# Three rounded-part products for the experts' second matrix

### What is the reference?

```python
def _L0_ffn_ref(hidden_states, combine_weights, top_idx, W1, b1, W2, b2):
    ...
    x = hidden_states.reshape(-1, d)                # 512 tokens used here, 256 channels
    tok = top_idx.T                                 # 8 experts, 512 list entries each
    gathered = x[tok]
    h = jax.nn.gelu(jnp.einsum('ecd,edf->ecf', gathered, W1) + b1[:, None, :])
    out_e = jnp.einsum('ecf,efd->ecd', h, W2) + b2[:, None, :]
    e_ids = jnp.arange(tok.shape[0])[:, None]
    w = combine_weights[tok, e_ids]
    weighted = (out_e * w[..., None]).reshape(-1, d)
    out = jnp.zeros_like(x).at[tok.reshape(-1)].add(weighted)
    ...
x = x + _L0_ffn_ref(_layernorm(x, axis=-1), ...)    # FF = 1024
```

### What does the change do?

ScalarE copies the second matrix of the next expert into rounded parts (fp32r), four tiles of 128x512, and GpSimd subtracts them from the original for the remainders; these tiles lie where the state-space block's tensors were. Gelu is written to PSUM, beside its input in the same bank. From there VectorE copies the rounded part and subtracts for the remainder. The second product becomes three products for each hidden tile: rounded by rounded, rounded by remainder, remainder by rounded. The weight of the slot is applied by ScalarE while it rounds the output from PSUM, and by VectorE within the subtraction. Rounds after the first, which only lists longer than 128 would need, keep the float32 product. Some semaphores of earlier stages are shared, to free the numbers. The core of the diff:

```diff
+        PARTS = FT // 2
+        over = ExitStack()
+        w2_hi = [[sb(over, f"w2_hi{i}_{n}", [P, 2 * C], F32R) for n in range(PARTS)] for i in range(2)]
+        w2_lo = [[sb(over, f"w2_lo{i}_{n}", [P, 2 * C], F32R) for n in range(PARTS)] for i in range(2)]
+        over.close()
...
         hid = sb(mam, "hid", [P, FT, P])
+        hid_hi = sb(mam, "hid_hi", [P, FT, P], F32R)
+        hid_lo = sb(mam, "hid_lo", [P, FT, P], F32R)
         coef_slot = sb(mam, "coef_slot", [P, E])
-        o_s = sb(mam, "o_s", [P, C])
         o_hi = sb(mam, "o_hi", [P, C], F32R)
...
+            def weight_lows():
+
+                for e in range(E):
+                    src = w2[e % RING][:].rearrange("p f c -> p (f c)")
+                    if e >= 2:
+                        pool.wait_ge(f_o, e - 1)
+                    for n in range(PARTS):
+                        pool.wait_ge(f_wh, PARTS * e + n + 1)
+                        pool.tensor_tensor(w2_lo[e % 2][n][:], src[:, n * 2 * C:(n + 1) * 2 * C],
+                                           w2_hi[e % 2][n][:].bitcast(F32), ALU.subtract).then_inc(f_ws, 1)
+
+            weight_lows()
...
                         e = E * r + RING * q + i
-
+                        for f in range(FT if isinstance(r, int) else 0):
+                            dve.wait_ge(f_he, FT * e + f + 1)
+                            made = psum[:, f % 4, P:2 * P]
+                            dve.tensor_copy(hid_hi[:, f, :], made).then_inc(f_hh, 1)
+                            dve.wait_ge(f_hh, FT * e + f + 1)
+                            dve.tensor_tensor(hid_lo[:, f, :], made, hid_hi[:, f, :].bitcast(F32),
+                                              ALU.subtract).then_inc(f_hs, 1)
                         dve.wait_ge(f_o, e + 1)
-                        dve.tensor_scalar(o_s[:], psum[:, 4 + i % 2, 0:C], coef_slot[:, RING * q + i:RING * q + i + 1], None,
-                                          ALU.mult).then_inc(f_os, 1)
                         dve.wait_ge(f_oh, e + 1)
-                        dve.tensor_tensor(o_lo[:], o_s[:], o_hi[:].bitcast(F32), ALU.subtract).then_inc(f_ol, 1)
+                        dve.scalar_tensor_tensor(out=o_lo[:], in0=psum[:, 4 + i % 2, 0:C],
+                                                 scalar=coef_slot[:, RING * q + i:RING * q + i + 1],
+                                                 in1=o_hi[:].bitcast(F32), op0=ALU.mult, op1=ALU.subtract)\
+                            .then_inc(f_ol, 1)
...
+            def weight_highs(e, first, final):
+
+                act.wait_ge(ld_e[e % RING], 32 * (e // RING + 1))
+                if e >= 2:
+                    act.wait_ge(f_o, e - 1)
+                src = w2[e % RING][:].rearrange("p f c -> p (f c)")
+                for n in range(first, final):
+                    act.activation(w2_hi[e % 2][n][:], src[:, n * 2 * C:(n + 1) * 2 * C], ACT.Copy).then_inc(f_wh, 1)
...
-                    act.activation(warm_out[:], a_neg[:, 0, 0:1], ACT.Gelu_apprx_tanh)
+                    act.activation(warm_out[:], ident[:, 0:1], ACT.Gelu_apprx_tanh)
                     for i in range(RING):
                         e = E * r + RING * q + i
                         for f in range(FT):
                             act.wait_ge(f_h, FT * e + f + 1)
-                            act.activation(hid[:, f, :], psum[:, f % 4, 0:P], ACT.Gelu_apprx_tanh,
+                            where = psum[:, f % 4, P:2 * P] if isinstance(r, int) else hid[:, f, :]
+                            act.activation(where, psum[:, f % 4, 0:P], ACT.Gelu_apprx_tanh,
                                            bias=b1_t[:, FT * (RING * q + i) + f:FT * (RING * q + i) + f + 1]).then_inc(f_he, 1)
-                        act.wait_ge(f_os, e + 1)
-                        act.activation(o_hi[:], o_s[:], ACT.Copy).then_inc(f_oh, 1)
+                        if isinstance(r, int) and e + 1 < E:
+                            weight_highs(e + 1, 0, PARTS)
+                        if e == 0 if isinstance(r, int) else i == q == 0:
+                            act.wait_ge(f_cse, r + 1)
+                        act.wait_ge(f_o, e + 1)
+                        act.activation(o_hi[:], psum[:, 4 + i % 2, 0:C], ACT.Copy,
+                                       scale=coef_slot[:, RING * q + i:RING * q + i + 1]).then_inc(f_oh, 1)
 
             longest = longest_list(act)
             for t in range(TT):
+                if t == INLINE:
+                    act.wait_ge(v_yo, INLINE + 1)
+                    weight_highs(0, 0, PARTS // 2)
                 act.wait_ge(f_ln, t + 1)
                 act.activation(f_hi[:, t, :], f_nat[t], ACT.Copy).then_inc(f_hi_done, 1)
+            weight_highs(0, PARTS // 2, PARTS)
...
                         pe.wait_ge(ld_e[i], 32 * (EG * r + q + 1))
                         for f in range(FT):
                             if f >= 4:
-                                pe.wait_ge(f_he, FT * e + f - 3)
+                                pe.wait_ge(f_hs if isinstance(r, int) else f_he, FT * e + f - 3)
                             for k in range(CK):
                                 last = pe.matmul(psum[:, f % 4, 0:P], w1[i][:, k, f * P:(f + 1) * P],
                                                  xg_t[:, k, RING * q + i, :],
@@ -2150,12 +2196,23 @@
                             last.then_inc(f_h, 1)
                         if i > 0:
                             to_tokens(q, i - 1)
-                        pe.wait_ge(f_he, FT * (e + 1))
+                        if not isinstance(r, int):
+                            pe.wait_ge(f_he, FT * (e + 1))
                         if i == 0:
                             pe.wait_ge(f_cse, r + 1)
                         for f in range(FT):
-                            last = pe.matmul(psum[:, 4 + i % 2, 0:C], hid[:, f, :], w2[i][:, f, :],
-                                             start=(f == 0), stop=(f == FT - 1))
+                            where = psum[:, 4 + i % 2, 0:C]
+                            if not isinstance(r, int):
+                                last = pe.matmul(where, hid[:, f, :], w2[i][:, f, :], start=(f == 0), stop=(f == FT - 1))
+                                continue
+                            pe.wait_ge(f_hs, FT * e + f + 1)
+                            if f % 2 == 0:
+                                pe.wait_ge(f_ws, PARTS * e + f // 2 + 1)
+                            cols = slice(f % 2 * C, (f % 2 + 1) * C)
+                            for w, x_ in ((hid_hi, w2_hi), (hid_hi, w2_lo), (hid_lo, w2_hi)):
+                                last = pe.matmul(where, w[:, f, :], x_[i % 2][f // 2][:, cols],
+                                                 start=(f == 0 and w is hid_hi and x_ is w2_hi),
+                                                 stop=(f == FT - 1 and w is hid_lo))
                         last.then_inc(f_o, 1)
                     to_tokens(q, RING - 1).then_inc(f_sc, 1)
```

More of the change, by code:

```diff
@@ L251, in perceiver_kernel @@
         s_dve, s_pool, s_act = sem("s_dve"), sem("s_pool"), sem("s_act")
-        s_psc, s_xhl, f_rs = (sem(n) for n in ("s_psc", "s_xhl", "f_rs"))
-        s_id, s_pstat, s_pln, s_platt, s_pevac, s_pq, s_pqe, s_pwk, s_pwke, s_plo = (sem(n) for n in (
-            "s_id", "s_pstat", "s_pln", "s_platt", "s_pevac", "s_pq", "s_pqe", "s_pwk", "s_pwke", "s_plo"))
+        s_lat, f_rs = (sem(n) for n in ("s_lat", "f_rs"))
+        s_id, s_pstat, s_pln, s_platt, s_pevac, s_pq, s_pqe, s_pwk, s_pwke = (sem(n) for n in (
+            "s_id", "s_pstat", "s_pln", "s_platt", "s_pevac", "s_pq", "s_pqe", "s_pwk", "s_pwke"))
         s_cmv, s_csh, s_cz, s_cn, s_khi, s_klo, s_qcur = (sem(n) for n in (
@@ L280, in perceiver_kernel @@
             "idx tab oh cnt val pre pos b1 b1e").split())
-        (f_stat, f_ln, f_hi_done, f_lo_done, f_hl, f_ct, f_cte, f_pick, f_turn, f_turned, f_cs, f_cse, f_gat,
-         f_gate, f_h, f_he, f_o, f_os, f_oh, f_ol, f_sc, f_sce, f_b2, f_b2e, f_shift, f_all, f_fin, f_done) = (
+        (f_stat, f_ln, f_hi_done, f_lo_done, f_hl, f_pick, f_turn, f_turned, f_cs, f_cse, f_gat,
+         f_gate, f_h, f_he, f_hh, f_hs, f_wh, f_ws, f_o, f_oh, f_ol, f_sc, f_sce, f_b2, f_b2e, f_shift, f_all, f_fin, f_done) = (
             sem("f_" + n) for n in (
-                "stat ln hi lo hl ct cte pick turn turned cs cse gat gate h he o os oh ol sc sce b2 b2e shift all "
+                "stat ln hi lo hl pick turn turned cs cse gat gate h he hh hs wh ws o oh ol sc sce b2 b2e shift all "
                 "fin done").split())
@@ L414, in load_queries @@
                     sp.dma_start(q_cur[rows, :, h, :], q_keep[rows, :, b * L:(b + 1) * L]).then_inc(ld_q, 16)
-            sp.wait_ge(s_xhl, 2)
+            sp.wait_ge(s_lat, 3)
             sp.dma_start(x_keep[:, 0], x_hi[:].bitcast(F32)).then_inc(st_x, 16)
@@ L420, in _ @@
             sp.dma_start(latt_keep[:, 0], latt_hi[:].bitcast(F32)).then_inc(st_keep, 16)
-            sp.wait_ge(s_plo, 1)
+            sp.wait_ge(s_lat, 4)
```

(30 more changed lines are left out.)

### Where does the old version spend its time?

One profiled execution on the slowest core, in us unless ns is written; L12 is line 12 of the kernel. 1 busy time (PEld: TensorE's weight loads), 2 busy tenths in 40 slices (PEclk: granted clock), 3 DMA queues, 4 the chain that ended last, 5 costly groups with the idle time before them and its releaser, 6 DMA issues.

```text
span 767.3 us, 14591 instructions
## 1 busy us (share of the span) xinstructions
PE 735.2 (96%) x5539; PEld 681.3 (89%) x5539; DVE 493.9 (64%) x1061; ACT 432.5 (56%) x1135; POOL 399.7 (52%) x355
## 2 busy tenths in 40 slices
PE   8999999999999999999999999999999886999995
PEld 8889999999998999999989999999999663578885
DVE  7574574556574667858777778686798886840102
ACT  2546456546355766566578666666656553734331
POOL 6515315302610389658838986587397978730000
PEclk9999999999999999999999999999999995999999
DMA  8742100011001200310211022000100107703800
GB/s 308 243 138 60 63 25 2 1 62 25 2 5 59 53 16 1 95 34 16 65 32 34 15 68 55 15 15 1 33 15 21 28 22 234 254 1 129 285 26 30
DMA packets 51418, 49.62 MB, mean 65 GB/s; under 512 B 19524, under 2 KB 46352, under 8 KB 50320
## 3 DMA queue, kind: packets, MB, share of 16 engines
q1 hardware_dynamic: 51344, 48.64, 20.9%
HBM read 44.10 MB, written 4.52 MB: 63 GB/s over the span
## 4 chain that ended last, share of the span: by engine, by line
PE 69%; POOL 14%; issue 8%; DVE 5%; ACT 3%; DMA 1%; POOLq 0%; DVEq 0%
PE psum L1701 18%; PE psum L1736 17%; PE psum L1717 5%; PE psum L2157 4%; PE psum L2147 4%; POOL work L630 3%; PE psum L1670 3%; POOL work L637 2%; POOL y_sum L643 2%; PE psum L1767 2%; PE psum L1677 2%; PE psum L1795 2%; POOL drive L777 1%; PE psum L1611 1%; PE psum L1777 1%
## 5 line engine op out<-in xcount | busy, mean ns | idle before, releaser
L1347 ACT ACTIVATE pt_hi<-psum 128x512 fp32r<-128x512 f32 (+1 forms) x192 | 87.2, 489 | 179.9 <-PE psum L1717 122.0
L1736 PE MATMUL psum<-kvn_hi,pt_hi 128*128 128x256 f32 x512 | 150.1, 293 | 0.0
L1736 PE MATMUL psum<-kvn_hi,pt_lo 128*128 128x256 f32 x512 | 144.3, 282 | 0.0
L1736 PE MATMUL psum<-kvn_lo,pt_hi 128*128 128x256 f32 x512 | 144.2, 282 | 0.0
L1043 DVE TENSOR_REDUCE rowmax<-psum 128x1 f32<-128x728 f32 x64 | 58.6, 915 | 79.2 <-PE psum L1701 79.2
L1736 PEld LDWEIGHTS psum<-kvn_lo,pt_hi 128*128 128x128 f32 x512 | 97.4, 190 | 0.2
L1736 PEld LDWEIGHTS psum<-kvn_hi,pt_hi 128*128 128x128 f32 x512 | 97.1, 190 | 0.2
L1736 PEld LDWEIGHTS psum<-kvn_hi,pt_lo 128*128 128x128 f32 x512 | 97.1, 190 | 0.0
L1701 PE MATMUL psum<-kvt_hi,qk_hi 128*128 128x364 f32 (+1 forms) x384 | 90.5, 344 | 0.0
L896 DVE TENSOR_TENSOR pt_lo<-psum,pt_hi 128x512 fp32r<-128x512 f32 x128 | 82.0, 682 | 8.2 <-ACT pt_hi L1347 8.2
L637 POOL TENSOR_TENSOR work<-work,bc 128x512 f32<-128x512 f32 x40 | 54.3, 1357 | 58.6 <-DVE work L974 58.6
(11 more groups left out here) (251 smaller groups left out, 1576.5 us busy)
## 6 DMA issues: line engine op xcount, KB each, us to landing
w<-in_L_ffn_W_dram SPq DMA_DIRECT2D x16, 1024.0 KB, 8.2
ctx_nat<-in_ctx_dram SPq DMA_DIRECT2D x8, 1024.0 KB, 5.1
bc<-dbc_keep SPq DMA_DIRECT2D x48, 128.0 KB, 4.5
q_cur<-q_keep SPq DMA_DIRECT2D x14, 128.0 KB, 3.0
q_keep<-q_t SPq DMA_DIRECT2D x1, 1536.0 KB, 6.0
wq_sb<-in_L_xattn_Wq_dram SPq DMA_DIRECT2D x1, 1024.0 KB, 10.6
wk_nat<-in_L_xattn_Wkv_dram SPq DMA_DIRECT2D x1, 1024.0 KB, 12.7
wv<-in_L_xattn_Wkv_dram SPq DMA_DIRECT2D x1, 1024.0 KB, 14.7
```

The source lines that it names most:

```text
L1347: act.activation(pt_hi[u][:, t0:t1, :], where[:, 0:(t1 - t0) * P].rearrange("p (t m) -> p t m", m=P), ACT.Copy)\
L1736: pe.matmul(PV, w[u][:, j, :], x_[slot][:, j, :], start=(j == 0 and w is pt_hi and x_ is kvn_hi), stop=False)
```

### How long did it take before?

| | before |
|---|---|
| median of three runs | 768.75 us (768.65 to 770.01) |
| profiled execution, its own time | 769.03 us |
| span in the profile | 767.3 us |
| TensorE busy | 735.2 us (96%) |
| VectorE busy | 493.9 us (64%) |
| ScalarE busy | 432.5 us (56%) |
| GpSimd busy | 399.7 us (52%) |
| mean granted TensorE clock | 0.984 |

### What happened to the run time?

Change in run time: -0.25%.

| | before | after |
|---|---|---|
| median | 769.12 us (10 runs) | 767.16 us (10 runs) |
| ratio | | 0.9975, interval 0.9965 to 0.9984 |
| span in the profile | 767.3 us | 765.4 us |
| round of experts: first product's start to first residual addition | 72.5 us | 69.5 us |
| last residual of the state-space block to the first expert's start | 6.3 us | 7.1 us |

The kernel got 2.0 us faster, 0.25%. The round itself gained 3.0 us, and the stretch just ahead of it lost 0.8 us. Two profiled executions also differ in earlier stages (0.6 us at this point; four kernels whose earlier stages are the same differ there by up to 1.6 us), so the last two rows are differences of times within one trace.

What follows compares the result with a forecast made beforehand. It took TensorE as nearly always busy in the last 75 us. Gains of 5.8 and 1.0 us, 6.8 in sum, less 3.5 to 4 returned by VectorE's splitting, net about 3: 766.0 us, range 763.5 to 770.5.

Steps and rivals of the forecast that it cites:

- The second product: On TensorE, per expert: 24 matmuls of 128x256 in about 2.9 us for 3.61; 0.7 us saved each, 5.8 over eight.
- The weight straight from PSUM: At the end of each group, where TensorE waits for o_lo: the 0.48 us scaling leaves the chain, 1.0 us gained.
- VectorE's splitting paces the first product: First product waits for VectorE's hidden-tile splits, 0.65 us a tile against TensorE's 0.47; 3.5 to 4 us given back.
- The estimate of 0.28 us for one operation: VectorE's copy or subtraction of a 128x128 hidden tile, estimated from a 128x256 copy from PSUM at 0.405 us.
- the feared 0.85 us a tile: VectorE's split per hidden tile: first product ends near 5.0 us, kernel about 772 us; slower by over 0.2% had 0.18.
- GpSimd's subtractions fit and run an expert ahead: GpSimd's weight subtractions, 4 x 1.36 us an expert, fit within the period and run an expert ahead.

### Why was the prediction right, and which of its terms were off?

The main cause of the 2.0 us gained is the second product: as 24 rounded-part matmuls it keeps TensorE for 2.85 us per expert, as 16 float32 records for 3.45 us. With the float32 product put back and all else left, the kernel took 4.9 us more (772.01 us for 767.16). More than half of that gain is given back by VectorE.

**The forecast as a whole.** It said about 3 us faster, 766.0 us in a range of 763.5 to 770.5. The median was 767.16 us, 2.0 us faster. The direction and the main mechanism (a shorter second product, part of it given back because VectorE must split the hidden tiles) held. Two effects that it did not name, a gain of 0.9 us and a loss of 0.8 us, nearly cancel, and that is luck.

**The second product, forecast 5.8 us.** It is worth 0.6 us an expert, 4.9 us by the traces and by the run. The forecast set 24 x 0.122 us against the 3.61 us that the timeline shows for the old product; that difference is 0.68 us, or 5.5 us over eight experts, and not 5.8. The 3.61 us contain the tail of the last matmul, under which the next product already runs; the distance from its start to the next product's start is 3.45 us. The new product was sized by such distances and the old one by a duration. This is one term mis-sized.

**The weight straight from PSUM, forecast 1.0 us.** It is worth 0.7 us: TensorE's two waits for the output's remainder fell from 3.0 to 2.3 us. A kernel with this part alone took 768.84 us for 769.07, no difference beyond the measurement (ratio 0.9995, 0.9985 to 1.0005). The removed operation cost 0.48 us, but the two that took over its work got 0.05 us longer each.

**VectorE's splitting paces the first product, forecast 3.5 to 4 us given back.** The mechanism is right, and 3.5 us was measured. The first product takes 4.12 to 4.18 us for 3.73. With VectorE making only the rounded part of each tile, and the third product taking that part again, it was 3.73 us again, the round 3.5 us shorter, and the kernel at 763.42 us. The forecast's own terms, 0.4 to 0.5 us in seven experts, add up to 2.8 to 3.5 us; the first expert, which lost 0.56 us, was not among them. Inside the term two errors nearly cancelled, which is luck too: a tile's split costs 0.52 us, from copy to copy, where 0.65 was estimated, and VectorE begins 1.2 us after the second product (708.92 for a first product that starts at 707.74) where 1.0 was assumed. The fourth tile's parts are ready after 3.4 us (710.81 + 0.29 = 711.10) for 3.6, and the first product ends 0.76 us later for 0.6. The estimate of 0.28 us for one operation held (0.281 and 0.292), and with it the feared 0.85 us a tile did not come.

**GpSimd's subtractions fit and run an expert ahead.** The forecast said that GpSimd's subtractions of the weights cost nothing. As a sum this is right: four take about 5 us of 7.75, and TensorE never waits for them. The step fails in what it leaves out. Ahead of the round GpSimd begins with the first expert's subtractions while VectorE normalizes the last tile of tokens from SBUF and subtracts its rounded part for the remainder, both from SBUF. Those two operations took 1.56 and 0.97 us for 0.41 and 0.43, and they lie on the path to the first expert: 0.8 us lost. When GpSimd waited until they were done, both were back at their old durations, the first expert started 0.8 us sooner after the last residual of the state-space block, and the kernel took 766.51 us. VectorE's subtraction of the normalized tile ended at 689.60 us, 0.3 us after GpSimd's second subtraction (686.68 + 2.63 = 689.31); the normalization ended at 688.14, 0.14 us after the first, which was 1.32 us long (688.00).

GpSimd's four subtractions took 5.34 us there and 5.07 us in the kernel where they had been held back, so GpSimd lost 0.3 us as well. These times fit an engine that stands until the other's instruction is over better than one that is slowed throughout; the trace gives only starts and ends, so the standing itself is inferred. The Trainium skill, page "SBUF — State Buffer", section "SBUF: two separate sides", describes such a lock: VectorE's second port pair is GpSimd's only one, and it is held for a whole instruction, be it by GpSimd or by a VectorE operation that is in a two-port mode or has two SBUF inputs (the latter only against a GpSimd operation that reads SBUF). The trace agrees on the wait for the end; that the normalization, which has one SBUF tensor as input, ran in a two-port mode is not shown by any row. The page also says that whoever starts first has the lock. Here the trace does not agree, as far as the recorded starts go: the normalization started 0.10 us before GpSimd's instruction and was still the one held. VectorE's subtractions on the hidden tiles, which read one operand from PSUM, took 291 to 294 ns in all 64 cases, with GpSimd busy or not.

**A gain that was not forecast.** Before, TensorE waited for all eight gelus before the second product: 0.46 us in the first expert of each group, 0.9 us in all. Now it waits tile by tile for the split tiles, and this wait is gone.

The ledger, in us, from traces and runs: second product -4.9, gelu waits -0.9, weight from PSUM -0.7, pacing +3.5, hold-up ahead of the round +0.8; together -2.2, as the two traces show for these stretches (-3.0 and +0.8); the medians moved by -2.0. The terms are not strictly independent, so the agreement says little.

**Open.** Whether the splits would be held back if gelu were written to SBUF was not tried. Nor was a kernel that keeps the whole split but takes it off the first product's path. ScalarE and VectorE finish the previous expert's output before they turn to the new hidden tiles: ScalarE's first gelu starts 0.65 us and VectorE's first copy 1.2 us into the first product. What the other order would give back is open too.

### What carries over to other kernels?

When an operation is traded for cheaper matmuls whose operands another engine must split, set that engine's time per tile against TensorE's, and add how late it can begin: here 0.52 against 0.47 us a tile, begun 1.2 us late, gave back 3.5 of some 6.5 us. Size old and new work by the distance from start to start, not by a duration for one and a distance for the other. And ask of every operation given to GpSimd which VectorE operations from SBUF run beside it, also outside the stage that is changed.

### What did the runs show of the hardware?

- A 128x256 VectorE operation from SBUF to SBUF went from 0.41 to 1.56 us beside a GpSimd subtraction of 1.32 us, and one with two SBUF inputs from 0.43 to 0.97 us; with one input in PSUM a 128x128 subtraction stayed at 0.29 us beside the same kind of GpSimd work.
- On 128x256, ScalarE's rounding took 0.42 us from SBUF and 0.47 us from PSUM with a scale per partition; VectorE's subtraction took 0.43 us from SBUF and 0.48 us from PSUM with the scale folded in.
- Writing gelu into the unused part of a bank that TensorE fills before and after did not lengthen TensorE's product in the six experts that are not the first of a group: 3.73 us with and without it, once VectorE kept up.
- With 128x128 stationary and 128x256 moving tiles and a weight load before each matmul, a float32 product took 0.43 us (3.45 us for eight) and a rounded-part product 0.12 us (2.85 us for 24), from start to start.
